# Attention layer's node stage: logits and shares for all node tiles at once, and unused TensorE products in the waits

## What was changed

The attention tables of all 52 tiles are loaded in four parts at the head of the stage, TensorE transposes the 16 edge rows of all 52 tiles at once, and logits, exponential and shares are each one set of instructions over all tiles instead of 13 sets over 4 tiles. The weight and bias loads come after the first chunk's loads. TensorE's own transposes per step are now the sums alone, with a semaphore that the attention waits for. TensorE also makes three products a step whose result nobody reads: two of 128x512 before the transposes of the normalized chunk and one between those and the product.

```diff
@@ -1525,23 +1525,24 @@
     W2 = 2 * HEADS
     DEEP = 3
     with Phase(nc, "n2") as ph:
+        PARTS = 4
         w, mean_b = ph.sb("w", [P, KH, D]), ph.sb("mean_b", [P, D])
         X, H, neg, O = (pair_of(ph, n, [P, CT, D]) for n in ("X", "H", "neg", "O"))
         hT = pair_of(ph, "hT", [P, KH, CN])
-        att = pair_of(ph, "att", [P, CT, W2])
-        both_l, both_w = (pair_of(ph, n, [P, 2, CT, HEADS]) for n in ("both_l", "both_w"))
-        top, den = (pair_of(ph, n, [P, CT, HEADS]) for n in ("top", "den"))
+        att = ph.sb("att", [P, NT, W2])
+        both_l, both_w = (ph.sb(n, [P, 2, NT, HEADS]) for n in ("both_l", "both_w"))
+        top, den = (ph.sb(n, [P, NT, HEADS]) for n in ("top", "den"))
         agg = ph.sb("agg", [P, CT * HEADS, HID])
         stats, mv = pair_of(ph, "stats", [P, CT, 6]), pair_of(ph, "mv", [P, CT, 2])
         std, rstd, shift = (pair_of(ph, n, [P, CT]) for n in ("std", "rstd", "shift"))
         ps = ph.ps("psU", DEEP * CT * D)
         psU = [ps[:, r * CT * D:(r + 1) * CT * D] for r in range(DEEP)]
         psd = ph.ps("psd", 1024)
-        dd_of = lambda n: psd[:, n % 2 * 512:n % 2 * 512 + CT * W2].rearrange("p (t n) -> p t n", n=W2)
+        dd = psd[:, 0:NT * W2].rearrange("p (t n) -> p t n", n=W2)
         S = ph.sem
-        w_in = S("w_in")
-        att_in, h_in, x_in, x_stored, o_stored = ([S(f"{n}{p}") for p in range(2)]
-                                                  for n in ("att_in", "h_in", "x_in", "x_stored", "o_stored"))
+        w_in, att_in = S("w_in"), S("att_in")
+        h_in, x_in, x_stored, o_stored = ([S(f"{n}{p}") for p in range(2)] for n in ("h_in", "x_in", "x_stored", "o_stored"))
+        sums_done = S("sums_done")
         back_done, link_l, l_done, w_done = S("back_done"), S("link_l"), S("l_done"), S("w_done")
         link_w, share_done, link_h, h_done = S("link_w"), S("share_done"), S("link_h"), S("h_done")
         neg_done, exp_done, link_x, x_done = S("neg_done"), S("exp_done"), S("link_x"), S("x_done")
@@ -1563,14 +1564,20 @@
 
             @block.sync
             def _(sp):
-                sp.dma_start(w[:, :, :], by_half(dram["mean_w"])).then_inc(w_in, 16)
-                sp.dma_start(mean_b[:, :], on_all(dram["mean_b"], D)).then_inc(w_in, 16)
+                for q in range(PARTS):
+                    part = NT // PARTS
+                    sp.dma_start(att[:, q * part:(q + 1) * part, :],
+                                 dram["att_tab"][q * part * P:(q + 1) * part * P, :].rearrange("(t p) n -> p t n", p=P)
+                                 ).then_inc(att_in, 16)
+
+                def weights_in():
+                    sp.dma_start(w[:, :, :], by_half(dram["mean_w"])).then_inc(w_in, 16)
+                    sp.dma_start(mean_b[:, :], on_all(dram["mean_b"], D)).then_inc(w_in, 16)
+
                 sp.dma_start(dram["deg_row"][:, :], acc[W2:W2 + 1, KH, 0:NP]).then_inc(deg_out, 16)
 
                 def loads(n):
                     p = n % 2
-                    after(sp, share_done, n - 1)
-                    sp.dma_start(att[p][:, :, :], node_rows(dram["att_tab"], n)).then_inc(att_in[p], 16)
                     after(sp, link_x, n - 1)
                     sp.dma_start(H[p][:, :, :], node_rows(dram["tab1"][:, 0:D], n)).then_inc(h_in[p], 16)
                     after(sp, norm_done, n - 1)
@@ -1584,6 +1591,8 @@
                 def step(new, mid, old):
                     if new is not None:
                         loads(new)
+                    if new == 0:
+                        weights_in()
                     if mid is not None:
                         residual_out(mid)
 
@@ -1602,10 +1611,8 @@
             def _(act):
                 act.preload_act_table_set(EXP_LN)
 
-                def weights(n):
-                    act.wait_ge(l_done, n + 1)
-                    after(act, h_done, n - 1)
-                    nc.scalar.activation(both_w[n % 2][:, :, :, :], both_l[n % 2][:, :, :, :], ACT.Exp).then_inc(w_done, 1)
+                act.wait_ge(l_done, 1)
+                nc.scalar.activation(both_w[:, :, :, :], both_l[:, :, :, :], ACT.Exp).then_inc(w_done, 1)
 
                 def negative(n):
                     act.wait_ge(h_done, n + 1)
@@ -1646,9 +1653,6 @@
                         relu(old)
                     if mid is not None:
                         negative(mid)
-                    if new is not None:
-                        weights(new)
-                    if mid is not None:
                         exponential(mid)
                         deviations(mid)
 
@@ -1656,41 +1660,40 @@
 
             @block.vector
             def _(dve):
-                dve.wait_ge(w_in, 32)
-
-                def logits(n):
-
-                    ch = Chain(dve, link_l, n * 3)
-                    l, dd, p = both_l[n % 2], dd_of(n), n % 2
-                    dve.wait_ge(att_in[p], 16 * (n // 2) + 16)
-                    nc.vector.tensor_tensor(l[:, 0, :, :], att[p][:, :, 0:HEADS], att[p][:, :, HEADS:W2], ALU.add)
-                    dve.wait_ge(back_done, n + 1)
-                    ch.link(nc.vector.tensor_tensor(l[:, 1, :, :], dd[:, :, HEADS:W2], att[p][:, :, HEADS:W2], ALU.add))
+                def logits():
+
+                    ch = Chain(dve, link_l)
+                    l = both_l
+                    dve.wait_ge(att_in, 16 * PARTS)
+                    nc.vector.tensor_tensor(l[:, 0, :, :], att[:, :, 0:HEADS], att[:, :, HEADS:W2], ALU.add)
+                    dve.wait_ge(back_done, 1)
+                    ch.link(nc.vector.tensor_tensor(l[:, 1, :, :], dd[:, :, HEADS:W2], att[:, :, HEADS:W2], ALU.add))
                     ch.link(nc.vector.scalar_tensor_tensor(out=l[:, :, :, :], in0=l[:, :, :, :], scalar=0.2,
                                                            in1=l[:, :, :, :], op0=ALU.mult, op1=ALU.max))
-                    ch.link(nc.vector.tensor_tensor(top[p][:, :, :], l[:, 0, :, :], l[:, 1, :, :], ALU.max))
+                    ch.link(nc.vector.tensor_tensor(top[:, :, :], l[:, 0, :, :], l[:, 1, :, :], ALU.max))
                     nc.vector.tensor_tensor(l[:, :, :, :], l[:, :, :, :],
-                                            top[p][:, :, :].unsqueeze(1).to_broadcast([P, 2, CT, HEADS]),
+                                            top[:, :, :].unsqueeze(1).to_broadcast([P, 2, NT, HEADS]),
                                             ALU.subtract).then_inc(l_done, 1)
 
-                def shares(n):
-
-                    ch = Chain(dve, link_w, n * 3)
-                    w, d, dd = both_w[n % 2], den[n % 2], dd_of(n)
-                    dve.wait_ge(w_done, n + 1)
+                def shares():
+
+                    ch = Chain(dve, link_w)
+                    w, d = both_w, den
+                    dve.wait_ge(w_done, 1)
                     ch.link(nc.vector.tensor_tensor(d[:, :, :], dd[:, :, 0:HEADS], w[:, 1, :, :], ALU.mult))
                     ch.link(nc.vector.scalar_tensor_tensor(out=d[:, :, :], in0=d[:, :, :], scalar=1e-16,
                                                            in1=w[:, 0, :, :], op0=ALU.add, op1=ALU.add))
                     ch.link(nc.vector.reciprocal(d[:, :, :], d[:, :, :]))
                     nc.vector.tensor_tensor(w[:, :, :, :], w[:, :, :, :],
-                                            d[:, :, :].unsqueeze(1).to_broadcast([P, 2, CT, HEADS]),
+                                            d[:, :, :].unsqueeze(1).to_broadcast([P, 2, NT, HEADS]),
                                             ALU.mult).then_inc(share_done, 1)
+                    dve.wait_ge(share_done, 1)
 
                 def attention(n):
 
                     heads = H[n % 2][:, :, :].rearrange("p t (h n) -> p (t h) n", n=HID)
-                    of_head = lambda j: both_w[n % 2][:, j, :, :].rearrange("p t h -> p (t h)")
-                    dve.wait_ge(share_done, n + 1)
+                    of_head = lambda j: both_w[:, j, n * CT:(n + 1) * CT, :].rearrange("p t h -> p (t h)")
+                    dve.wait_ge(sums_done, n + 1)
                     dve.wait_ge(h_in[n % 2], 16 * (n // 2) + 16)
                     after(dve, h_done, n)
                     nc.vector.tensor_tensor(heads, heads, of_head(0).unsqueeze(2).to_broadcast([P, CT * HEADS, HID]), ALU.mult)
@@ -1743,37 +1746,33 @@
                 def step(new, mid, old):
                     if mid is not None:
                         attention(mid)
-                    if new is not None:
-                        logits(new)
-                        shares(new)
-                    if mid is not None:
                         residual(mid)
                     if old is not None:
                         table(old)
                     if mid is not None:
                         shifts(mid)
 
+                logits()
+                shares()
+                dve.wait_ge(w_in, 32)
                 unrolled(step)
 
             @block.tensor
             def _(pe):
-                pe.wait_ge(w_in, 32)
```

(27 more changed lines are left out.)

## The computation

```python
h = jnp.maximum(_layernorm(x, axis=-1), 0.0)
x = x + _L1_gnn_ref(h, edge_index, ...)          # graph attention, 8 heads of 32
h = jnp.maximum(_layernorm(x, axis=-1), 0.0)
x = x + _L2_gnn_ref(h, edge_index, L2_gnn_W, L2_gnn_b)
...
def _gat_conv(x, src, dst, W, att_src, att_dst, bias, heads, out_dim, concat):
    n = x.shape[0]
    h = (x @ W.T).reshape(n, heads, out_dim)
    a_s = jnp.sum(h * att_src, axis=-1)
    a_d = jnp.sum(h * att_dst, axis=-1)
    logits = jax.nn.leaky_relu(a_s[src] + a_d[dst], NEG_SLOPE)
    m = jax.ops.segment_max(logits, dst, num_segments=n)
    e = jnp.exp(logits - m[dst])
    den = jax.ops.segment_sum(e, dst, num_segments=n)
    alpha = e / (den[dst] + 1e-16)
    out = jax.ops.segment_sum(alpha[:, :, None] * h[src], dst, num_segments=n)
    out = out.reshape(n, heads * out_dim) if concat else out.mean(axis=1)
    return out + bias
...
out1 = jax.nn.elu(_gat_conv(x, src, dst, W0, att_src0, att_dst0, b0, HEADS, HID, True))   # the layer's result
...
def _L2_gnn_ref(x, edge_index, W, b):
    h = x @ W + b                                 # this product is made in the same node stage
```

## The kernel as it stood

| what | value |
|---|---|
| time, median of 3 runs | 5594.39 us (5590.69 to 5596.67) |
| profiled execution | 5591.82 us, span 5590.0 us |
| node stage with the change | from about 2842 us to about 3027 us |
| busy in 2900 to 2950 us | PE 32.71, DVE 43.52, ACT 23.10 us |
| granted TensorE clock, 2845 to 2874, 2900 to 2950, 2950 to 3000 us | 0.56, 0.83, 0.86 |
| times from shift to shift (L1740), in us | 12.94, 12.06, 13.45, 12.06, 12.05, 13.45, 12.05, 12.06, 13.44, 12.06, 12.05, 13.44 |
| DMA packets of SyncE's queue, 2841 to 3027 us | 27874, 39.5% of 16 engines' time |

### One profiled run, no edit

The page is one execution under the profiler, slowest core; times in us unless marked ns, Lnnn a source line. Parts: engine busy times, 40 slices in busy tenths (PEclk is TensorE's granted clock), DMA queues, the critical chain, the costliest instruction groups (busy, mean ns, idle before and its releaser), DMA issues. The chain is left out here.

```text
span 5590.0 us, 102811 instructions
## 1 busy us (share of the span) xinstructions
PE 4010.8 (72%) x23237; PEld 3345.4 (60%) x23237; DVE 3609.3 (65%) x8141; ACT 2034.9 (36%) x3850; POOL 3379.2 (60%) x3468
## 2 busy tenths in 40 slices
PE   5999999999886888888866555555553334333893
PEld 4888888888666888888855555555553333332231
DVE  5999999999656888888885444444453333333673
ACT  3666666666326656565634000000030000000670
POOL 2777777777117777777602777777737777776003
PEclk8999999999997999989878887777775555555896
DMA  6333333333235555555434333333341111111343
GB/s 204 106 104 103 104 103 104 102 105 103 82 102 136 128 126 128 127 126 127 120 107 128 111 109 109 108 109 107 104 139 28 28 28 28 28 27 24 83 115 103
DMA packets 434206, 553.83 MB, mean 99 GB/s; under 512 B 208293, under 2 KB 300121, under 8 KB 433753
## 3 DMA queue, kind: packets, MB, share of 16 engines
q0 software_dynamic: 153360, 378.57, 25.0%
q1 hardware_dynamic: 275234, 168.71, 11.4%
q10 hardware_dynamic: 5160, 1.66, 0.1%
HBM read 496.50 MB, written 58.92 MB: 99 GB/s over the span
## 5 line engine op out<-in xcount | busy, mean ns | idle before, releaser
L1926 POOL DMA_INDIRECT l_rows<-tmp_tab,src_sb x1624 | 1539.5, 948 | 506.1 <-issue 487.1
L2043 PE MATMUL l_psa<-l_sel,l_rows 128*128 128x128 f32 (+1 forms) x4872 | 963.1, 373 | 1043.8 <-DVE l_sel L1938 688.1
L2043 PEld LDWEIGHTS l_psa<-l_sel,l_rows 128*128 128x128 f32 (+1 forms) x4872 | 845.3, 244 | 1161.5 <-DVE l_sel L1938 750.8
L1952 DVE TENSOR_TENSOR acc<-acc,l_psa 128x256 f32 (+1 forms) x1664 | 584.1, 351 | 1194.3 <-PE l_psa L2043 1024.2
L503 POOL DMA_INDIRECT l_rows<-tmp_tab,l_idx x832 | 883.3, 1062 | 375.1 <-issue 252.1
L1166 POOL DMA_INDIRECT l_rows<-tmp_tab,src_sb x832 | 794.4, 955 | 325.8 <-issue 236.3
L801 PE MATMUL l_psw<-l_fw,l_ssp 128*128 128x256 f32 x3328 | 763.7, 383 | 0.0
L801 PEld LDWEIGHTS l_psw<-l_fw,l_ssp 128*128 128x128 f32 x3328 | 616.4, 190 | 154.2 <-issue 77.3
L1486 PE MATMUL l_psa<-l_sel,l_rows 128*128 128x128 f32 x3328 | 602.2, 310 | 56.8 <-DVE acc L1386 55.5
L1486 PEld LDWEIGHTS l_psa<-l_sel,l_rows 128*128 128x128 f32 x3328 | 508.6, 218 | 73.8 <-DVE acc L1386 61.6
L1386 DVE TENSOR_TENSOR acc<-acc,l_psa 128x384 f32 x832 | 460.5, 554 | 103.4 <-DVE acc L1386 9.2
(11 more groups left out here) (326 smaller groups left out, 5961.6 us busy)
## 6 DMA issues: line engine op xcount, KB each, us to landing
l_rows<-tmp_tab,src_sb POOLq DMA_INDIRECT x2456
l_edge<-in_edge_t SPq DMA_DIRECT2D x104, 256.0 KB
l_own<-tmp_tab SPq DMA_DIRECT2D x1280, 1.0 KB
l_own<-tmp_tab ACTq DMA_DIRECT2D x1280, 1.0 KB
l_own<-tmp_tab ACTq DMA_DIRECT2D x1280, 0.2 KB
l_own<-tmp_tab SPq DMA_DIRECT2D x1280, 0.2 KB
tmp_x<-n_X SPq DMA_DIRECT2D x39, 512.0 KB
n_X<-in_x SPq DMA_DIRECT2D x26, 512.0 KB
```

The lines of the kernel that those rows point to most:

```text
L1926: nc.gpsimd.indirect_dma_start(out=rows[g % ROWS][:, t, :], out_offset=None, in_=table[:, :], in_offset=bass.IndirectOffsetOnAxis(ap=sh["s ...
L1952: nc.vector.tensor_tensor(a, a, p, ALU.add).then_inc(added, 1)
L2043: last = nc.tensor.matmul(by_tile(g)[0:n, t, k * P:(k + 1) * P], left[:, f:f + n], sel[b][:, t, :], start=True, stop=True)
```

## Timing with the edit

Run time stayed within half a per cent, up by 0.39%.

The change made the kernel slower. It took 5613.58 us (median of 8 runs, 5610.76 to 5621.68), beside 5593.65 us for the kernel before on the same chip (8 runs, 5589.9 to 5596.72). The two medians give a ratio of 1.0036; the estimated ratio is 1.0039, 95% interval 1.0029 to 1.0050. The forecast of 5609 us, slower, in a range of 5598 to 5619 us, held the time.

What follows compares the result with a forecast made beforehand. The prediction took a loop over VectorE, ScalarE and TensorE to set the node stage's step. Its terms, +17 for the start, +2 for unused products, -3 for the clock, gave about +15 us: 5609 us, range 5598 to 5619.

Steps and rivals of the forecast that it cites:

- the start: Head of the node stage: attention begins 15 to 20 us later with nothing hiding it, counted as +17 us.
- the cost of the unused products: TensorE's steps: two products end about 0.2 us after the normalize, +2 us over ten steps; the third fits the ReLU wait.
- Taking logits and shares out of the step saves nothing: Node stage's steps: logits and shares lie in VectorE's wait for the exponential, so removing them shortens the step by almost nothing.
- The failed term was the load: Stage head: 6656 table packets of 64 bytes need about 14 us, or 17 us at 42 ns a packet.
- The chain behind the load: Stage head: the logits' chain over all tiles, scaled by width, takes about 9.5 us, 2.8 us of it the reciprocal.
- 3 us returned: Long steps: if products hold the clock, up to 1.4 us each, some 6.5 us with the first; half counted.
- the price: TensorE's steps: 512 columns of unused product cost about 0.6 us.
- The forecast's own way to a smaller loss: Whole stage: packets at twice the rate, start only 9 us, full clock returning 6.5 us; then 5598 us, no change.

## Review

### Why the prediction was right, and which of its terms were not

The forecast was 5609 us, 15 us over the kernel before, and 5613.58 us was measured, 20 us over it. The direction was right and the start of the stage was one of its two real causes. That the size came out is luck: the start was priced twice too dear, and the cost of the unused products, the larger cause, was missed.

**The cause.** The kernel is slower because TensorE makes two unused 128x512 products ahead of the transposes of the normalized chunk, which every step waits for, and because the first attention comes later. Of the 19.5 us by which the stage grew, 8.15 us lie ahead of the first attention. The rest came with the unused products: leaving all three out took the twelve steps from 164.78 to 150.30 us and lengthened the stretch behind the last shift from 8.34 to 12.17 us, a net 10.7 us, and brought the program from 20 us over the kernel before to 6.2 us over it. Moving the two behind the product, with as much work, did the same (5.5 us over it, twelve steps of 150.48 us). Putting two alone into the kernel before made it 19.4 us slower.

**Taking logits and shares out of the step saves nothing: right.** This was read from a step of before that has none and was as long. With the merge and no unused products the short steps took 12.02 us instead of 12.05, and the stage was 8.7 us longer, 8.0 us of it ahead of the first attention. The logits had run on VectorE while it would have waited for ScalarE's exponential anyway.

**The start: right in kind, 17 us forecast, 8.15 us measured.** The failed term was the load. It was priced at 14 to 17 us for 6656 packets of 64 bytes, once from a single small load of 2.9 us and once from the mean packet of a stage whose packets are mostly 1 KB. All four parts were there 6.66 us into the stage, where the small load of before, which stood behind those of weights and bias, was there after 5.44 us: 1.2 us more. That bounds a packet at 6.66 x 16 / 6656 = 16 ns on each of 16 engines, the fixed part included, instead of 42. From 2841.4 to 2848.1 us the queue moved 6951 packets, most of them these, with the 16 engines 83.1% busy: 12.8 ns a packet. The Trainium skill, in the page "DMA: Bandwidth & Descriptors", section "Measured (HBM→SBUF, 128 partitions, SWDGE, issued from GpSimd)", gives about 10.5 ns a packet for its smallest transfer, 0.67 us over 64 packets, measured on another issuing path. That is whole time over packets; taken so, this load had 6.66 us over 6656 packets, 1.0 ns, so the page's figure does not carry over to it as a price.

The chain behind the load was priced well: 9.5 us forecast, 9.90 us measured (2848.08 to 2857.98), against 2.97 us for one chunk before. The reciprocal took 2.75 us of it for 416 columns, where an addition of 416 columns takes 0.59. The Trainium skill, "VectorE: DVE Perf Modes", section "First, the fixed hardware budget", says that the reciprocal is an iterative divide with a repeat count of 8; the trace agrees in that it is dearer a column: from 0.353 us for 32 columns to 2.75 us for 416 it is 6.2 ns a column, against about 1.04 ns for the addition. That the start splits into 1.2 us of load and 6.9 us of chain is read from the trace; no run took one away alone.

**The unused products: +2 us less 3 us returned forecast, +10.7 us measured** (against the merged kernel without them). This is the step that failed, in three places.

First, the price. A product was taken at 0.6 us, from a row of 611 ns. That row counts instructions, and a product is two of them: the 416 of the row are 208 products. At the full clock the two products took 1.88 us and not 1.2. In the one step where they ran so, the transposes began 2.79 us after the shift instead of 2.31, 0.48 us late where 0.2 was forecast, and the step took 12.44 us.

Second, the clock at which they run. In the nine other steps, sums or products or both ran partly at the lower clock, the sums up to 1.97 us instead of 1.09 and the two products 2.35 to 3.62 us instead of 1.88. In the next step the transposes began 4.37 us after the shift, and it took 14.02 us. The transposes feed ReLU, negative, exponential and residual, which set the step, so the delay passed through whole. An estimate from these rows: of the 19.3 us by which the transposes of ten steps came late, 4.8 us (ten times 0.48) would be there at the full clock, and 14.5 us came with the lower one.

Third, what the products do to the clock. The forecast counted 3 us back for steps with transposes at full speed. The transposes did run at full speed in ten of 13 chunks (1.04 to 1.10 us), and so did the product behind them in most (3.72 us, against 5.41 to 6.75 us in two of three steps before). The long steps of before had cost 1.4 us each: 0.88 us in the transposes and the rest in a product so slow that the table waited 0.4 us for it. That came back. But in the other steps VectorE is still at the residual or the statistics when the product ends, so a product that ends earlier saves nothing and leaves TensorE idle for longer ahead of the next sums: 3.86 us in nine steps, where it had been 3.9 us in one of three. In the step followed here the sums behind that wait ran at a granted clock of 0.50 (1.2 GHz), and the transposes and product at 1.00 (2.4 GHz). Before the change the lower clock fell every third step on transposes and product; now it fell on sums and unused products in nine of ten steps. The gain from the higher clock shows at the end, where the last table does wait for the product: the last stretch took 8.34 us instead of 10.65.

The Trainium skill, "TensorE: Matmul & The Clock Gate", section "What's actually happening", says "the default state is throttled, and activity releases the throttle"; the traces agree in part, with 1.97 us for eight transposes after 3.86 us idle and 1.04 us for eight behind the sums and two products; but in the kernel before, eight transposes took 1.09 us right after 3.89 us idle, and the next eight 1.97 us. One would infer from it that filling waits pays, and the runs show that it depends on which wait. Filling the short wait behind the transposes alone made the twelve steps 3.9 us longer; filling the one for the table as well gave 150.48 us, no better than filling none.

**The sum.** The forecast was +17 +2 -3, about +15 us. The stage shows +8.15 for the start, +13.67 for the steps and -2.31 at the end, +19.5 us. The start was taken too dear by 9 us and the products too cheap by 12, so the total came out near because two errors cancel. The forecast's own way to a smaller loss had the start at 9 us, which is what came, and the clock at full speed throughout, which did not.

**What stays open.** Which wait of TensorE exactly makes the clock fall in which step isn't settled: with an idle 3.85 us ahead of them the sums ran fast and the transposes slow in some steps, and the sums slow in others. That a product which ends earlier is what brings the lower clock back is argued from the timelines; no run changed the product's time alone. How the products' cost splits into their own time and the clock (4.8 and 14.5 us above) was read from steps of the trace, and not tried apart.

### What to carry to other kernels

Filler work on an engine that works in order delays whatever stands behind it. Ahead of the instructions that the next step hangs on, two products a step made twelve steps 14.3 us longer here than behind them, and cost more than at the full clock, since most ran at the lower one. Behind such instructions they can be free, as in the wait for the table, but they gained nothing in time, and one product alone in the short wait for the ReLU cost 3.9 us. Work that already lies in an engine's wait for another gains next to nothing by being merged (0.03 us a step here), and merging it over all tiles puts the whole of it ahead of the first tile (8 us). Before a row's mean is used as a price, see how many instructions of the row make up one operation of the program. Price small packets by a load of such packets, and not by the mean of a queue that carries large ones.

### What was not expected of the hardware

Four loads of 104 KB in 64-byte pieces, 6656 packets, landed within 6.66 us of the start of the stage. Meanwhile a packet of the queue took one of the 16 engines 12.8 ns in the mean. The lower clock fell on other work than before: beside products of 3.72 us TensorE stood idle 3.86 us in nine steps, and the eight transposes behind that took 1.97 us in seven of them, where they had taken 1.09 us. The same idle time of 3.89 us before the change had left them at 1.09 us.
